# A spectral convolution on one core: the last product of the inverse transform in four strips of 32 columns, with output runs of 4 KB

## The diff under test

An output run becomes eight rows of the picture (4 KB, contiguous in HBM) where it was four (2 KB). A partition of a slot then holds one channel's run of 4 KB, where it held runs of 2 KB of two channels. The stationary operand of a `rows` matmul has 32 columns instead of 64, and the moving one is the 128 columns of one pair of channels instead of 256 of two pairs. An octet takes 96 such matmuls instead of 24, four of them to neighbouring strips of 32 PSUM partitions. The evictions write contiguously, with the same number of elements.

```diff
-RO = 4
+RO = 8
...
-        ob = wall[:, 0:NS * OCT * W].rearrange("p (k u r w) -> p k r u w", k=NS, u=2, r=RO)
-        obs = wall[:, 0:NS * OCT * W].rearrange("p (k u n) -> p k u n", k=NS, u=2)
+        ob = wall[:, 0:NS * OCT * W].rearrange("p (k n) -> p k n", k=NS)
...
-            return out.rearrange("b (t u c) (x r) w -> (b t) (c x) u (r w)", t=NOCT, u=2, r=RO)[t]
+            return out.rearrange("b (t c) (x r) w -> (b t) (c x) (r w)", t=NOCT, r=RO)[t]
...
-                pool.dma_start(out_oct(t), obs[:, k, :, :], accum_op=ALU.add).then_inc(s_os[k], 16)
+                pool.dma_start(out_oct(t), ob[:, k, :], accum_op=ALU.add).then_inc(s_os[k], 16)
...
-                    for r in range(2):
+                    for r in range(RO // 2):
                         for n, (a, part) in enumerate(((0, 0), (1, 0), (0, 1))):
-                            src = pcs[:, k % 2, part, :].rearrange("p (u s w) -> p s u w", u=2, s=2)
-                            for half in range(2):
-                                mm = pe.matmul(ps_c2[i][k % 2][half * 2 * MODES:(half + 1) * 2 * MODES, r * 2 * W:(r + 1) * 2 * W],
-                                               hinv[a][:, 2 * i + r, :], src[:, half], start=n == 0, stop=n == 2)
+                            for pair in range(OCT // 2):
+                                mm = pe.matmul(ps_c2[i][k % 2][pair * C:(pair + 1) * C, r * W:(r + 1) * W],
+                                               hinv[a][:, i * RO // 2 + r, :], pcs[:, k % 2, part, pair * W:(pair + 1) * W],
+                                               start=n == 0, stop=n == 2)
                     mm.then_inc(s_c2, 1)
...
-                act.activation(ob[:, k, 0:2, :, :], ps_c2[0][k % 2][:, :].rearrange("p (r u w) -> p r u w", r=2, u=2), ACT.Copy,
-                               scale=wout[:, 0:1]).then_inc(s_oe, 1)
+                act.activation(ob[:, k, 0:512], ps_c2[0][k % 2][:, :], ACT.Copy, scale=wout[:, 0:1]).then_inc(s_oe, 1)
...
-                dve.tensor_scalar(ob[:, k, 2:4, :, :], ps_c2[1][k % 2][:, :].rearrange("p (r u w) -> p r u w", r=2, u=2),
-                                  wout[:, 0:1], None, ALU.mult).then_inc(s_oo, 1)
+                dve.tensor_scalar(ob[:, k, 512:1024], ps_c2[1][k % 2][:, :], wout[:, 0:1], None, ALU.mult).then_inc(s_oo, 1)
```

## The program it belongs to

```python
x = x + _L0_conv_ref(_gn(x), L0_conv_weight)
x = x + _L1_conv_ref(_gn(x), L1_conv_weight_real, L1_conv_weight_imag)

def _L1_conv_ref(x, weight_real, weight_imag):
    x_ft = jnp.fft.rfft2(x, norm='ortho')
    x_crop = x_ft[:, :, :mx, :my]
    out_modes = jnp.einsum('bixy,ioxy->boxy', x_crop, w)
    out_ft = out_ft.at[:, :, :mx, :my].set(out_modes)
    return jnp.fft.irfft2(out_ft, s=(Hv, Wv), norm='ortho')
```

## Where the time went without the edit

| what | value |
|---|---|
| time, median of 3 runs | 707.68 us (703.24 to 707.95) |
| the profiled execution, its own time | 704.98 us |
| span of that execution's profile | 703.3 us |
| TensorE busy (PE) | 627.9 us, 89% |
| its weight loads (PEld) | 562.3 us, 80% |
| VectorE busy (DVE) | 526.0 us, 75% |
| ScalarE busy (ACT) | 446.2 us, 63% |
| GpSimd busy (POOL) | 244.3 us, 35% |
| DMA queue of the adds | 17408 packets, 33.56 MB |
| the adds, issue to landing | 64 of 512 KB, 18.8 us in the median |

### Profiler output for the unedited kernel

How to read it: one execution, slowest core, us unless ns; L and a number is a source line. 1 busy time by engine, 2 the same in 40 slices (tenths; PEclk the granted TensorE clock), 3 DMA queues, 4 the chain that set the end, 5 groups by cost and what they waited for, 6 DMA issues and landing times. The chain is left out here.

```text
span 703.3 us, 21438 instructions
## 1 busy us (share of the span) xinstructions
PE 627.9 (89%) x7539; PEld 562.3 (80%) x7539; DVE 526.0 (75%) x1322; ACT 446.2 (63%) x1030; POOL 244.3 (35%) x440
## 2 busy tenths in 40 slices
PE   6998999999999999999999998379989999888850
PEld 3697988989999999999899997268878888777740
DVE  5577999997998998998998754688855665555540
ACT  4864765755877787787797564269995664444430
POOL 0000412421431540451352144455534555444440
PEclk9998999999999999999999999579999999999985
DMA  9397999855655656655655332000005999999999
GB/s 252 97 291 207 241 249 245 226 150 165 180 166 152 180 162 169 174 155 158 176 167 147 111 102 62 4 4 4 4 4 92 206 206 206 206 206 206 206 207 170
DMA packets 161094, 111.08 MB, mean 158 GB/s; under 512 B 5001, under 2 KB 144393, under 8 KB 161033
## 3 DMA queue, kind: packets, MB, share of 16 engines
q1 hardware_dynamic: 143625, 76.70, 39.6%
q0 software_dynamic: 17408, 33.56, 26.3%
HBM read 43.13 MB, written 67.11 MB: 157 GB/s over the span
## 5 line engine op out<-in xcount | busy, mean ns | idle before, releaser
L735 ACT ACTIVATE arena<-bank,bias_x,rstd_x 128x128 f32<-128x128 f32 x512 | 193.4, 463 | 86.9 <-PE bank L547 84.4
L547 PE MATMUL bank<-arena 128*128 128x128 f32 x1024 | 141.9, 282 | 0.9 <-ACT arena L712 0.9
L565 PE MATMUL bank<-arena 128*128 128x128 f32 x1024 | 136.1, 276 | 0.8 <-ACT arena L735 0.8
L586 PE MATMUL bank<-t,arena 128*128 128x64 f32 x1024 | 130.5, 271 | 1.3 <-ACT arena L727 1.1
L586 PEld LDWEIGHTS bank<-t,arena 128*128 128x128 f32 x1024 | 125.4, 193 | 2.9 <-issue 2.0
L565 PEld LDWEIGHTS bank<-arena 128*128 128x128 f32 x1024 | 125.1, 193 | 1.1 <-ACT arena L735 1.0
L547 PEld LDWEIGHTS bank<-arena 128*128 128x128 f32 x1024 | 124.5, 192 | 1.8 <-ACT arena L712 1.0
L959 DVE TENSOR_TENSOR arena<-arena,bank 128x512 f32<-128x512 f32 x128 | 87.4, 683 | 36.1 <-PE bank L565 34.7
L680 PE MATMUL bank<-wall,t 128*64 128x256 f16 x1536 | 97.0, 276 | 15.2 <-DVE wall L1054 15.2
L361 POOL TENSOR_TENSOR mstage<-mstage,dc 32x1 f32<-32x1 f32 x15 | 2.7, 180 | 304.7 <-ACT mstage L768 304.7
L472 POOL DMA_DIRECT2D out_dram<-wall x64 | 77.1, 1205 | 87.0 <-DVE wall L1060 81.1
(11 more groups left out here) (105 smaller groups left out, 711.5 us busy)
## 6 DMA issues: line engine op xcount, KB each, us to landing
arena<-in_x_dram SPq DMA_DIRECT2D x64, 512.0 KB, 4.2
out_dram<-arena SPq DMA_DIRECT2D x128, 256.0 KB, 2.5
out_dram<-wall POOLq DMA_DIRECT2D x64, 512.0 KB, 18.8
wall<-in_w_real_dram SPq DMA_DIRECT2D x16, 256.0 KB, 3.7
wall<-in_w_imag_dram SPq DMA_DIRECT2D x16, 256.0 KB, 4.2
arena<-in_tables_band_dram SPq DMA_DIRECT2D x1, 711.0 KB, 4.2
t<-in_tables_dram SPq DMA_DIRECT2D x1, 256.0 KB, 6.0
t<-in_tables_dram SPq DMA_DIRECT2D x1, 176.0 KB, 2.3
```

Of the source, the lines that this page charges most:

```text
L547: mm = pe.matmul(ps_1[j % 2][:, q * P:(q + 1) * P], xs[:, e, c, :], tband[:, 0, c, :], start=True, stop=True)
L565: mm = pe.matmul(ps_2[k][:, q * W:(q + 1) * W], v[:, k, q, :], tband[:, 1, Q * jk + q, :], start=True, stop=True)
L586: mm = pe.matmul(ps_f1[:, q * 2 * MODES:(q + 1) * 2 * MODES], x1[:, (j - FL) % 4, q, :], fh, start=True, stop=True)
L735: ac = act.activation(v[:, j % 2, q, :], ps_1[j % 2][:, q * P:(q + 1) * P], ACT.Identity, bias=bias_x[:, e, c:c + 1], scale=rstd_x[:, e, c ...
```

## Expected

TensorE was to bound the inverse: 64 octets at 3.25 us take 208 us from 529.8 to 738, plus some 5 us gives 743 against a span of 703.3, 40 more; forecast 746 us, range 714 to 785.

## On the chip

The edit cost 1.0% of the run time.

The changed kernel takes 710.19 us in the median of 20 runs (705.51 to 715.18), the kernel before 703.12 us in the median of 20 (700.20 to 708.86). The ratio is 1.0102, with a 95% interval of 1.008 to 1.0123: about 7 us slower. I had forecast 746 us and a range of 714 to 785 us.

What follows compares the result with a forecast made beforehand.

Steps and rivals of the forecast that it cites:

- What binds the stage before: Inverse, before the change: the adding DMA binds at about 2.5 us an octet, 206 GB/s; TensorE has some 0.45 us slack.
- the pace of 27 ns: Inverse, TensorE: each weight load with its matmul takes 27 ns, so the 96 of an octet take 2.6 us.
- TensorE sets the end, 738 us: Inverse: TensorE at 3.25 us an octet exceeds the DMA's 2.5; 64 octets take 208 us from 529.8, to 738 us.
- The runs of 4 KB lie off the path: Inverse, output adds: whatever the 4 KB runs save the DMA does not shorten the time, as TensorE sets the end.
- the way to the other side: Inverse: four strips hide their loads (1.7 us an octet), DMA binds at 2.4, end 697 us; over 1% faster: 8%.

## Looking back

### Why the prediction was wrong

The forecast was 746 us, slower by 6%; measured were 710.19 us, slower by 1.0%. The direction was right, the size and the cause were not.

**The cause of the 1.0%** is TensorE's wait for its own code. With four times as many products the code of one image grows from 256 to 832 weight loads and matmuls, and it is written out three times: the first image, a loop over 14, the last. Over the run the instruction queue moved 46 packets of about 16 KB instead of 39; from 525 to 560 us, early in the inverse, there were six instead of two. TensorE stood still there for 1.44, 1.92 and 3.37 us in the middle of octets and ran the octet and a half after the last gap at the lower clock, and the DMA queue of adds, which sets the end, fell to 102 GB/s between 545 and 555 us. With the first of the three copies taken into the loop, and the products and adds untouched, the time fell from 710.19 to 701.05 us, and the packets from 46 to 42; with one copy left there were 39, as before. That the engine waits for these packets is inferred: the gaps come behind the same matmuls in every kernel with three copies, and go with the copies.

**What binds the stage before** was read rightly: the adding DMA, with 20 us for 8 octets at a constant 206 GB/s, and TensorE with 0.45 us of slack an octet. The adds were still the bound after the change: 211 GB/s, 2.49 us an octet.

**The step that failed: the pace of 27 ns.** From the second stage, which mixes the channels, I took 48 matmuls in 1.30 us, 27 ns each with only 32 moving columns, for the shortest pace of a load and a matmul, and got 2.6 us for the 96 of an octet. They took 1.45 us, 15 ns each. The 27 ns belonged to products with a stationary operand of 128 columns over the whole array; the 96 have 32 columns each in strips of their own, and four of them took 60 ns, as long as the one product of 64 columns and 256 moving ones that they replace (24 in 1.43 us). The pace of one shape did not carry over to the other. The Trainium skill, TensorE: Matmul & The Clock Gate, section "Back-to-back issue gap", gives a floor of about 25 ns for up to 64 moving columns; the 27 ns of the mixing products agree with it, but the products in four strips, with 128 moving columns each, ran at 15 ns, below that floor, and the measurement decides. The Trainium skill, on the same page, Part 3 ("Packing small matmuls — row/col tiling"), says that matmuls placed in different tiles of the array, columns of tiles among them, run concurrently; the trace agrees, with four of them in 60 ns.

**TensorE sets the end, 738 us**, with 3.25 us an octet: this followed from the 27 ns and fell with it. At 1.45 + 0.65 = 2.10 us an octet TensorE stays under the DMA's 2.49.

**The runs of 4 KB lie off the path**: wrong for the same reason. Alone, with the 24 wide products kept, they brought 0.4% (700.55 us, ratio 0.9958, with an interval of 0.2 to 0.7%); 64 octets at 2.49 instead of 2.54 us an octet would bring 3.6 us, which lies within it. This is also the way to the other side that I had named, with the octet at 2.4 us and the end at 697 us; its first half, a pace of four strips at which the DMA stays the bound, came true. What it lacked, and so did my sum, is the code. The narrow products alone, with the 2 KB runs kept, took 713.32 us, 1.3% more than before.

**What I left out**: a term for the code, which my sum put at nothing. The page before shows a queue for instructions (39 packets, 0.64 MB), and I didn't ask what a fourfold number of products adds to it, or when. The Trainium skill, Runtime: NRT & Kernel Launch, section "Instruction fetch mechanics", says that code comes in blocks of 16 KiB (256 instructions) over a DMA queue of the sequencer's own while the present block runs, and that crossing into the next block is mostly hidden. The traces agree on the block: 0.75 MB in 46 packets is 16 KB each, and the gaps of 1.92 and 3.37 us in the changed kernel stand 125 matmuls, that is 250 loads and matmuls, apart. They don't agree on the hiding at this pace: with the adds cut to an eighth of their bytes, gaps of 0.83 to 1.57 us were left, and with the full adds the longest was 4.12 us.

**Which gaps cost**: those early in the stage, where fewer than eight slots are filled and every missed eviction leaves the DMA engines without work. The gaps at the last image (1.93 and 4.12 us) look worse, and what they cost can't be seen. With the first image in the loop TensorE stood still for 8.2 us at the last image and the kernel took 701.05 us; with the last image in the loop as well these gaps were gone, and it took 700.54 us.

### What to carry to other kernels

Before cutting a product into more and smaller ones, count the instructions, and how often their code is written out. Here each copy of an image peeled from the loop added three or four packets to the instruction queue, and its code was due just when the pipeline filled or drained. Judge a pace only by rows of the same shape (stationary columns, strips, moving columns); four strips of 32 columns ran at 15 ns a product here, where products over the whole array took 27 ns. And weigh a gap by the queue behind it: with eight adds in the queue some 8 us of standing still cost nothing that could be seen, while early in the stage some 7 us, with the slow products behind them, cost the DMA engines 9.6 us of work.

### What the hardware showed that I had not expected

- Cutting 24 products into 96 with the same work left TensorE's time for them unchanged, 1.43 and 1.45 us.
- TensorE's loop of 832 loads and matmuls shows no gap of over 0.5 us once it has been round, and from 560 to 670 us the kernel with one copy of the code has no packet in the instruction queue at all: what was fetched once stays. The Trainium skill, Advanced Engine Details and Errata, section "ISA Cache", gives TensorE 128 KB, and by an estimate from the blocks of 256 instructions above the 832 are 52 KB of it.
- An adding DMA of the same 512 KB is issued in 0.87 us of GpSimd's time when its runs are 4 KB, and in 1.20 us when they are 2 KB.
- Adds with runs of 4 KB go only 2.3% faster than with 2 KB (2.49 and 2.54 us for 512 KB), though the packets are half as many.
